# x read back by chunks, dense matmuls dealt out by step width, and the residual one tile behind, in an attention and gate layer

### What is the reference?

```python
xn = layernorm(x)                                   # x: 8 x 2048 x 1024, f32
q, k, v = heads(split(xn @ c_attn_w.T + c_attn_b))  # 16 heads of 64
q_lat, k_lat, v_lat = q @ q2l_w.T + q2l_b, k @ kv2l_w.T + kv2l_b, v @ kv2l_w.T + kv2l_b   # 32 wide
q_lat, k_lat = rope(q_lat), rope(k_lat)
att = softmax(causal((q_lat @ wqk_w.T + wqk_b) @ k_lat.T * 32 ** -0.5))
y = (att @ v_lat) @ l2o_w.T + l2o_b
s = merge_heads(y) @ cproj_w.T + cproj_b
g = silu((silu(xn @ wg.T) * (xn @ wu.T)) @ wd.T)    # 3072 hidden, int weights / 127
out = x + s * g
```

### Which lines change?

- The plan deals out dense matmuls by a fixed number for each width of a step (7.6 for 512 queries, 5.6, 4.0 and 2.2 for the diagonal ones), with at most 16 owed. Before, each step got a share of the total in proportion to its width plus 100, which is 6.2, 4.9, 3.6 and 2.3, with no cap. The gates are as before: a CP tile of chunk c is let in in group 3 for j over c and i from 3.
- x is read back in four chunks of 512 tokens, 8 loads of 256 KB each, every chunk once the D item (7, ch) is done, into the columns of that chunk in `hbuf`. One f32 tile is two strips of 256 f32, in the place of two bf16 products. The four buffers between multiply and add move to the products from 16 on.
- `final` waits once for all four D (7, c), and the add of x of a tile is given out behind the multiply of the next tile.

```diff
--- before.py
+++ after.py
@@ -248,13 +248,12 @@
     emit(first, 10 ** 6)
     emit([("NT", 3)], 4)
 
-    mm = sum(size[q[0]] if q[0] != "BO" else 4 for q in late if q[0] != "CP" or q[2] < 2)
-    weight = [x_span(j, i)[1] + 100 for (g, j, i) in X_STEPS]
-    per = mm / sum(weight)
+
+    room = {512: 7.6, 384: 5.6, 256: 4.0, 128: 2.2}
     owed = 0.0
     for n, (g, j, i) in enumerate(X_STEPS):
         plan.append(("X", n))
-        owed += per * weight[n]
+        owed = min(owed + room[x_span(j, i)[1]], 16.0)
         k = int(owed)
         owed -= k
 
@@ -373,12 +372,18 @@
             return ce[:, CE[nm][0]:CE[nm][1]]
 
 
-        hb_f = hbuf[:].bitcast(F32)
+        hb3 = hbuf[:].rearrange("p (t c) -> p t c", t=NHT)
 
         def xt_piece(d, ch):
-            return hb_f[:, d * 2048 + ch * 512: d * 2048 + (ch + 1) * 512]
-
-        tmp_f = [hb_f[:, 16384 + b * 512: 16384 + (b + 1) * 512] for b in range(4)]
+            return hb3[:, 2 * d:2 * d + 2, ch * 512:(ch + 1) * 512].bitcast(F32)
+
+        def tmp_f(n):
+            b = 16 + 2 * (n % 4)
+            ch = n // 8
+            return hb3[:, b:b + 2, ch * 512:(ch + 1) * 512].bitcast(F32)
+
+        def two(a):
+            return a.rearrange("p (a b) -> p a b", a=2)
 
         def wc(g, d):
             o = g * 1024 + d * 128
@@ -392,7 +397,7 @@
         xnT_in = [sem("xnT_in%d" % b) for b in range(3)]
         raw_in = [sem("raw_in%d" % b) for b in range(NRAW)]
         w_in = [sem("w_in%d" % b) for b in range(NSLOT)]
-        xt_in = [sem("xt_in%d" % b) for b in range(NCT)]
+        xt_in = [sem("xt_in%d" % b) for b in range(4)]
         out_st = sem("out_st")
 
         set_v = sem("set_v")
@@ -460,16 +465,17 @@
                 transpose(tt)
 
 
-            k = ITEM_NO[("D", 7, 3)]
-            sy.wait_ge(full[k % 2], k // 2 + 1)
-            sy.wait_ge(full[(k - 1) % 2], (k - 1) // 2 + 1)
-            for d in range(NCT):
-                sy.dma_start(out=hb_f[:, d * 2048:(d + 1) * 2048],
-                             in_=dram["xT"][d * 128:(d + 1) * 128, :]).then_inc(xt_in[d], 16)
+            for ch in range(4):
+                k = ITEM_NO[("D", 7, ch)]
+                sy.wait_ge(full[k % 2], k // 2 + 1)
+                for d in range(NCT):
+                    sy.dma_start(out=xt_piece(d, ch),
+                                 in_=two(dram["xT"][d * 128:(d + 1) * 128, ch * 512:(ch + 1) * 512])
+                                 ).then_inc(xt_in[ch], 16)
             for n in range(32):
                 ch, d = n // 8, n % 8
                 sy.wait_ge(add_v, n + 1)
-                sy.dma_start(out=out_h[d * 128:(d + 1) * 128, ch * 512:(ch + 1) * 512],
+                sy.dma_start(out=two(out_h[d * 128:(d + 1) * 128, ch * 512:(ch + 1) * 512]),
                              in_=xt_piece(d, ch)).then_inc(out_st, 16)
             sy.wait_ge(out_st, 32 * 16)
 
@@ -865,21 +871,28 @@
             def final(d, ch):
                 n = 8 * ch + d
                 k = ITEM_NO[("CP", d, ch)]
-                tm = tmp_f[n % 4]
                 if n == 0:
                     bias_out()
                     ve.wait_ge(bo_v, 2)
+
+                    for c in range(4):
+                        kd = ITEM_NO[("D", 7, c)]
+                        ve.wait_ge(done[kd % 2], kd // 2 + 1)
                 ve.wait_ge(full[k % 2], k // 2 + 1)
-                kd = ITEM_NO[("D", d, ch)]
-                ve.wait_ge(done[kd % 2], kd // 2 + 1)
                 if n >= 4:
                     ve.wait_ge(add_v, n - 3)
-                ve.scalar_tensor_tensor(tm, bank(k % 2), bout[:, d:d + 1],
-                                        gS[:, d * T + ch * 512: d * T + (ch + 1) * 512],
+                ve.scalar_tensor_tensor(tmp_f(n), two(bank(k % 2)), bout[:, d:d + 1],
+                                        two(gS[:, d * T + ch * 512: d * T + (ch + 1) * 512]),
                                         ALU.add, ALU.mult).then_inc(done[k % 2], 1)
+                if n >= 1:
+                    residual(n - 1)
+
+            def residual(n):
+                ch, d = n // 8, n % 8
+                k = ITEM_NO[("CP", d, ch)]
                 ve.wait_ge(done[k % 2], k // 2 + 1)
-                ve.wait_ge(xt_in[d], 16)
-                ve.tensor_tensor(xt_piece(d, ch), tm, xt_piece(d, ch), ALU.add
+                ve.wait_ge(xt_in[ch], 16 * NCT)
+                ve.tensor_tensor(xt_piece(d, ch), tmp_f(n), xt_piece(d, ch), ALU.add
                                  ).then_inc(add_v, 1)
 
 
@@ -921,6 +934,7 @@
                         finish_y(4 * g + j)
                 elif e[0] == "E":
                     finish_y(15)
+            residual(31)
 
 
         def scalar_prog(sc):
```

### What does the profiler show before the change?

The page is one execution under the profiler, slowest core; times in us unless marked ns, Lnnn a source line. Parts: engine busy times, 40 slices in busy tenths (PEclk is TensorE's granted clock), DMA queues, the critical chain, the costliest instruction groups (busy, mean ns, idle before and its releaser), DMA issues.

```text
span 1090.9 us, 18178 instructions; the slowest of 8 cores (1083.5 to 1090.9 us)
## 1 busy us (share of the span) xinstructions
PE 922.8 (85%) x6520; PEld 347.6 (32%) x6636; DVE 590.7 (54%) x792; ACT 480.8 (44%) x519; POOL 97.3 (9%) x173
## 2 busy tenths in 40 slices
PE   0266789799999999999999889988998888889665
PEld 0022344344444444444343322222222222222111
DVE  2234344367898999989999822224114220422377
ACT  2257332322222222222222267766776676666420
POOL 2000001100000000000000011021101111100010
PEclk9988899899999999999999989999999995999889
DMA  9995424300212122121221201010110106000754
GB/s 205 184 183 108 76 40 59 58 2 1 40 20 39 21 39 31 29 39 20 40 31 28 40 1 31 1 30 1 30 30 2 30 3 106 2 1 2 243 211 164
DMA packets 40742, 60.54 MB, mean 55 GB/s; under 512 B 19664, under 2 KB 19664, under 8 KB 39376
## 3 DMA queue, kind: packets, MB, share of 16 engines
q0 software_dynamic: 15120, 27.62, 17.5%
q1 hardware_dynamic: 25536, 31.74, 10.4%
HBM read 74.39 MB, written 8.39 MB: 76 GB/s over the span
## 4 chain that ended last, share of the span: by engine, by line
PE 57%; ACT 21%; issue 7%; DMA 6%; DVE 5%; POOL 2%; SPq 1%; ACTq 0%; DVEq 0%; POOLq 0%
PE PS L530 57%; ACT pT L972 18%; DMA hbuf<-x 4%; DMA hbuf<-xT 2%; POOL pT L523 2%; DVE hbuf L877 1%; ACT hbuf L941 1%; ACT L930 1%; DVE hbuf L758 0%; DVE mp L821 0%; DVE hbuf L759 0%; ACT pT L993 0%; DMA hbuf<-wqkv 0%; SPq L467 0%; SPq L447 0%
## 5 line engine op out<-in xcount | busy, mean ns | idle before, releaser
L530 PE MATMUL PS<-xnT,ring 128*128 128x512 bf16 x1492 | 358.0, 385 | 54.1 <-DMA xnT<-hbuf 40.8
L821 DVE TENSOR_REDUCE mp<-PS 128x2 f32<-128x1024 f32 (+3 forms) x320 | 325.8, 1061 | 46.2 <-PE PS L530 43.8
L972 ACT ACTIVATE pT<-PS 128x2048 bf16<-128x2048 f32 (+3 forms) x160 | 259.4, 1621 | 139.5 <-PE PS L530 139.3
L530 PEld LDWEIGHTS PS<-xnT,ring 128*128 128x128 bf16 x1536 | 141.7, 99 | 227.4 <-issue 85.3
L530 PE MATMUL PS<-hbuf,ring 128*128 128x512 bf16 x716 | 182.9, 386 | 7.1 <-issue 6.8
L852 DVE SCALAR_TENSOR_TENSOR xnT<-xnT,PS 128x512 bf16<-128x512 bf16 x32 | 22.0, 686 | 208.7 <-ACT xnT L1002 208.7
L530 PE MATMUL PS<-qT,kT 32*128 32x512 bf16 (+4 forms) x762 | 96.5, 374 | 44.8 <-DVE hbuf L877 23.2
L993 ACT ACTIVATE pT<-PS 128x512 bf16<-128x512 f32 x96 | 57.3, 597 | 136.5 <-PE PS L530 136.5
L996 ACT ACTIVATE pT<-PS 128x512 bf16<-128x512 f32 x96 | 57.3, 596 | 134.9 <-PE PS L530 131.7
L530 PEld LDWEIGHTS PS<-hbuf,ring 128*128 128x128 bf16 x768 | 63.9, 98 | 111.2 <-issue 54.3
L530 PEld LDWEIGHTS PS<-qT,kT 32*128 32x128 bf16 (+1 forms) x768 | 30.3, 93 | 138.8 <-issue 132.5
(11 more groups left out here) (64 smaller groups left out, 537.1 us busy)
## 6 DMA issues: line engine op xcount, KB each, us to landing
hbuf<-x SPq DMA_DIRECT2D x16, 512.0 KB, 7.2
hbuf<-xT SPq DMA_DIRECT2D x8, 1024.0 KB, 16.3
out<-hbuf SPq DMA_DIRECT2D x32, 256.0 KB, 2.4
ring<-wg POOLq DMA_DIRECT2D x24, 256.0 KB, 3.8
ring<-wu POOLq DMA_DIRECT2D x24, 256.0 KB, 4.4
hbuf<-wqkv POOLq DMA_DIRECT2D x24, 256.0 KB, 7.4
ring<-wd POOLq DMA_DIRECT2D x24, 256.0 KB, 4.6
ring<-wcp POOLq DMA_DIRECT2D x8, 256.0 KB, 4.6
```

The costliest lines, as they stand in the source:

```text
L530: return pe.matmul(out, lhsT, rhs, start=start, stop=stop, skip_group_check=True)
L821: ve.tensor_reduce(mp_buf(t, g)[:, 2 * hp:2 * hp + 2, c], pr[:, :, 0:N], AX.X, ALU.max).then_inc(m_v, 1)
L972: sc.activation(pT[n % 2][:].rearrange("p (h q) -> p h q", h=4)[:, :, 0:N], PS[:, 2048:4096].rearrange("p (h q) -> p h q", h=4)[:, :, 0:N] ...
```

### How fast was the old version?

| | |
|---|---|
| median of 3 runs | 1105.64 us (1092.44 to 1140.8) |
| the profiled execution | 1092.55 us |
| its span on the slowest core (the 8 cores) | 1090.9 us (1083.5 to 1090.9) |
| TensorE busy | 922.8 us (85%) |
| VectorE busy | 590.7 us (54%) |
| ScalarE busy | 480.8 us (44%) |
| chain that ended last, by engine | PE 57%, ACT 21%, issue 7%, DMA 6%, DVE 5% |

### What happened to the run time?

The kernel needs nearly the same time, 0.46% less.

The changed kernel takes 1088.26 us (median) against 1092.52 us of the kernel before, a ratio of 0.9954, 95% interval [0.9938, 0.9971]: faster by half a per cent, some 5 us. (The ratio and its interval leave out executions in which one die ran at a lower clock.) The profiled execution has a span of 1087.0 us against 1090.9 us.

The account below looks back on a forecast made before the run. The chain of score and exponential was taken to bound a full step, at 2.75 us. Gains of 30 us less costs of 21 gave 9 us from 1092.5; 15 less was forecast: 1077 us, between 1060 and 1096.

Parts of the forecast that it names:

- The stall goes: Last softmax steps of group 3: the wait for x, which makes five steps take 25.6 instead of 13.7 us, goes; 12.5 us less.
- The tail gets shorter: Behind the last step: some 20 output tiles on VectorE at about 1.5 us become 8; 12 tiles, 18 us less.
- the late residual brings nothing: Output tiles on VectorE: adding x one tile later was to gain nothing, VectorE being busy in both operations.
- Steps of eight matmuls: Softmax steps: 7.6 dense matmuls for about 6.2; about fifty steps at +0.1 us, 5 us, and some 2 us in diagonal steps.
- Four projection tiles at once: Fourth step of a chunk, 16 matmuls owed: four tiles against two PSUM banks, about 2 us, three times, 6 us.
- The forecast's way to slower: 24 tiles within the steps not hidden, TensorE waiting 1.5 us for each: 36 us, about 1113 us; slower 0.06.
- Bare steps at half the clock: Where dense work runs out: some 20 nearly bare steps at granted clock 0.50, 0.4 us each, 8 us.
- The rebate: Whole kernel: terms gave 9 us less, but 15 less was forecast, since some costs may not come together.

### Why the forecast gain came in at a third

The forecast was 15 us less; the time fell by 4.3 us (0.9954 of before). The main cause of the small gain is that the new plan, which deals out the dense matmuls, takes back most of what the chunked load of x and the late residual (the add of x one tile behind) bring. With these two alone the kernel took 1075.2 us (0.9833 of before), with the plan alone 1099.7 us (1.0069), with both 1088.3 us. Between the traces with the plan of before and with the new one, both with load and residual changed, the new plan costs 6.9 us up to the start of group 3 (the last of the four groups of heads) and 19.4 us in group 3, and saves 12.9 us behind the last step: 13.4 us lost. With the whole change and at most one projection tile in a step the kernel took 1074.3 us (0.9837), not apart from the 1075.2 us without the new plan: at its best here the plan gains nothing.

- **The stall goes: right.** The forecast took away 12.5 us, the wait of the last steps for x. With the load and the late residual alone the six steps concerned fell from 29.2 to 16.6 us.
- **The tail gets shorter: about right, for other sums.** 18 us were forecast, for 12 tiles fewer on VectorE at 1.5 us; 16.5 us came, and that this is near is luck. Behind the last attention result 19 tiles stood before and 8 after, so 11 fewer, 16.8 us at 1.53 us each. The statement that the late residual brings nothing, since VectorE is busy in both operations, was wrong: the distance of two tiles fell from 1.53 to 1.26 us at unchanged busy times of about 0.75 and 0.69 us. Before, an add waited for the multiply of its own tile and began 0.92 us after it; with another tile's add behind the multiply it begins after 0.67 us, before the record of the multiply ends. 0.27 us times 8 tiles is 2 us more saved. Against it, VectorE now stands idle for some 2.5 us, since the tiles left wait for their data: TensorE begins the projection only once VectorE has finished the last attention result, and eight matmuls then take 3.58 us at a granted clock of 0.50.
- **Steps of eight matmuls: right in kind and nearly in size.** Some 5 us were forecast, and 2 us in the diagonal, mostly narrower steps. The measured lag ahead of the folding of the weights is 6.9 us: 5.2 us in the 51 off-diagonal steps, 28 of which hold eight (0.18 us each), 1.2 us in diagonal steps, and 0.5 us ahead of the fifth step, as much as two traces of one kernel differ there. With 7.0 matmuls to a full step the same 51 steps took the time of before. Behind that point the steps of the folding, moved earlier, cost 6 us above the full steps instead of 9, and further steps of eight 2 us, so that group 3 began 5.8 us late.
- **Four projection tiles at once: the mis-sized term.** 2 us each, 6 in all, were forecast, from a wait for two PSUM banks; the three steps with four tiles took 6.79, 6.72 and 6.81 us, 12.1 us above three times 2.74. TensorE waited for a bank only 0.2 to 0.6 us in each. The first matmuls run at half the clock, since bare steps stand ahead of them: with these filled with unused matmuls the long steps fell to between 5.2 and 5.5 us. Most of the rest is that 16 matmuls stand in one step while later ones are bare. With one tile to a step, group 3 took 102.9 instead of 117.8 us, and the kernel 1074.3 us. The forecast's way to slower, a wait of 1.5 us for each of the 24 tiles, did not come: eight steps of chunk 3 with a tile each took 2.74 us.
- **Bare steps at half the clock: right, with too many of them.** 3.17 us against 2.74 was read from the stretch before in which the weights are folded, and just that came, in eleven full steps: 4.7 us instead of 8, since fewer steps were full and bare than the 20 assumed. The granted clock is 0.50 there, and with unused matmuls added it is 1.00 and the steps take 2.74 us; the kernel with more work took 1079.6 us (0.9867 of before).
- **The rebate: the step that failed outright.** The terms gave 30 less 21, or 9 us; the forecast was then put at 15, since some of the costs might not come together. All of the kinds came, and the costs were 25.4 us (12.6 us of lag at the last exponential, and the 12.8 us of stall that it hides): 5.8 us up to group 3, 12.1 in the three long steps, 4.7 in the bare ones, and 2.8 in other steps of group 3. With the gains as measured, 29.3 us, that leaves 3.9 us. Of the 11 us by which the forecast missed, 6 are the rebate, for which no row of the profile spoke; the 6 us too little for the long steps are in part made up by the bare ones.

The eight matmuls that wait for the last attention result take 3.58 us at a granted clock of 0.50, which is 0.45 us each, with the end of the last in it. The Trainium skill, "TensorE: Matmul & The Clock Gate", section "Wait — 56ns, not 53.3ns?" (in "The HAM clock gate"), gives the start-to-start time of matmuls of 512 columns as 426.7 ns at the low clock and 215.7 ns at the high one. The trace agrees with the low one.

How much of group 3's loss is clock and how much is bunching does not add up to one sum: filling the bare steps gave 9.2 us there, spreading the tiles 14.9 us, and the two overlap, since spreading also leaves fewer steps bare. The load and the late residual were not run apart. Of the 17.3 us between the spans before and with these two alone, 12.6 lie in group 3, where the wait for x was, 3.6 behind the last step, where the same 19 tiles are left, and 1.1 ahead of group 3. A kernel with the chunked load, seven matmuls to a step and spread tiles together was not tried.

### What carries over to other kernels?

Filler between the steps of a chain is worth what the step has room for, read from the trace: here seven matmuls were free, and an eighth cost 0.18 us in nearly every full step that held it. Filler used up early is missing later, where it would have kept TensorE's clock up, and work held back by a condition and then let go at once is dearer than the same work spread. When a change has two parts, price each alone: here one was worth 18 us, and the other took 13 of them back. And costs that were each read from rows are added up in full, unless a row shows that one hides behind another.

### What did the runs show of the hardware?

TensorE's clock fell to half though it had work in every step: in the bare steps of 3.17 us it still ran scores and value products in each (5.30 us busy of 9.40 at a granted clock of 0.50). Steps of the same kind with the four dense matmuls of one projection tile in each ran at 1.00 and took 2.74 us. On VectorE the next operation began 0.92 us after a multiply of 0.75 us when it waited for its result, and 0.67 us after it when it did not. And moving x in and the result out in strips of 1 KB, instead of rows of 8 and 2 KB, raised the packets of that queue from 25,536 to 37,184, but the share of time that they took only from 10.1 and 10.4% (the two kernels with long rows) to between 10.7 and 12.4% (the six traces with strips).
